# Layer norm in a graph network on one core: variance by one product of ones with the squares, inverse deviation as exp(-0.5 ln)

## The diff under test

The variance becomes one product of an all-ones 128x128 matrix with the squares: every partition gets the sum over the features for each of the chunk's nodes. ScalarE forms Ln(sum/128 + eps) from PSUM over the whole chunk and then Exp(-0.5 x) in place; VectorE multiplies that with the centred values straight from their PSUM bank. The 1/128 column products, the reciprocal, the diagonal, the spreading product and the copy of the centred values go. A bank of centred values is free for the next centring product when the multiplication has read it (before: when the copy had). In layer 0 both norms of chunk c-1 are hooked into chunk c, and the drain behind layer 0 has one norm less. The buffers of the final sigmoid move.

```diff
-    norm_sq, norm_dev, norm_diag = (buf[2], buf[5]), (buf[3], buf[6]), (buf[4], buf[7])
+    norm_sq, norm_rstd = (buf[2], buf[5]), (buf[3], buf[6])
...
-    DRAIN0 = "C c m0 V v m1 m2 S s m3 m4 C V S m5 m6".split()
+    DRAIN0 = "m0 c m1 v m2 s m3 m4 C V S m5 m6".split()
...
             def centered(norm, u):
                 st, n, c = norm
-                wait_if(pe, dev_ready[st], n)
+                wait_if(pe, normed[st], n)
                 pe.matmul(gate[2 * st][:, 0:CWS[c]], center[:], u, start=True, stop=True).then_inc(center_done[st], 1)
 
             def variance(norm):
 
                 st, n, c = norm
-                sw = CWS[c] // 4
                 pe.wait_ge(sq_ready[st], n + 1)
-                wait_if(pe, normed[st], n)
-                for i in range(4):
-                    last = pe.matmul(gate[2 * st + 1][0:sw, i:i + 1], norm_sq[st][:, sw * i:sw * (i + 1)], mean[:],
-                                     start=True, stop=True)
-                last.then_inc(var_done[st], 1)
-
-            def spread(norm):
-
-                st, n, c = norm
-                sw = CWS[c] // 4
-                pe.wait_ge(diag_ready[st], n + 1)
-                pe.matmul(gate[2 * st + 1][:, 0:CWS[c]], ones[0:sw, :], norm_diag[st][0:sw, 0:CWS[c]],
-                          start=True, stop=True).then_inc(spread_done[st], 1)
+                wait_if(pe, log_ready[st], n)
+                pe.matmul(gate[2 * st + 1][:, 0:CWS[c]], ones[:], norm_sq[st][:, 0:CWS[c]],
+                          start=True, stop=True).then_inc(var_done[st], 1)
...
             def hooks0(c):
-
-                hooks = {}
-                if c >= 2:
-                    hooks.update({1: [lambda: second_center(0, c - 2)], 5: [lambda: variance(norm1(0, c - 2))],
-                                  15: [lambda: spread(norm1(0, c - 2))]})
-                if c >= 1:
-                    hooks.update({4: [lambda: first_center(c - 1)], 9: [lambda: variance(norm0(c - 1))],
-                                  17: [lambda: spread(norm0(c - 1))]})
-                return hooks
+                return {} if c == 0 else {4: [lambda: first_center(c - 1)], 8: [lambda: variance(norm0(c - 1))],
+                                          19: [lambda: second_center(0, c - 1)], 23: [lambda: variance(norm1(0, c - 1))]}
...
-                                          at[1]: [lambda: variance(norm1(app, c - 1))],
-                                          at[2]: [lambda: spread(norm1(app, c - 1))]}
+                                          at[1]: [lambda: variance(norm1(app, c - 1))]}
...
-            def deviation(norm):
+            def inverse_deviation(norm):
                 st, n, c = norm
-                sw = CWS[c] // 4
+                rstd = norm_rstd[st][:, 0:CWS[c]]
                 act.wait_ge(var_done[st], n + 1)
-                wait_if(act, rstd_ready[st], n)
-                act.activation(small[0:sw, st, 0, :], gate[2 * st + 1][0:sw, 0:4], ACT.Sqrt,
-                               bias=epsc[0:sw, 0:1]).then_inc(std_ready[st], 1)
-
-            def keep(norm):
-
-                st, n, c = norm
                 wait_if(act, normed[st], n)
-                act.activation(norm_dev[st][:, 0:CWS[c]], gate[2 * st][:, 0:CWS[c]], ACT.Copy).then_inc(dev_ready[st], 1)
+                act.activation(rstd, gate[2 * st + 1][:, 0:CWS[c]], ACT.Ln, bias=epsc[:, 0:1],
+                               scale=1.0 / 128).then_inc(log_ready[st], 1)
+                act.wait_ge(log_ready[st], n + 1)
+                act.activation(rstd, rstd, ACT.Exp, scale=-0.5).then_inc(rstd_ready[st], 1)
...
-            for c in range(1, NC):
-                norms = ([norm1(0, c - 2)] if c >= 2 else []) + [norm0(c - 1)]
-                for part in (square, deviation, keep):
-                    for norm in norms:
-                        part(norm)
-                gelu(c - 1)
+            for c in range(NC - 1):
+                square(norm0(c))
+                inverse_deviation(norm0(c))
+                gelu(c)
+                square(norm1(0, c))
+                inverse_deviation(norm1(0, c))
...
-            def diagonal(norm):
-                st, n, c = norm
-                sw = CWS[c] // 4
-                dve.wait_ge(std_ready[st], n + 1)
-                wait_if(dve, diag_ready[st], n)
-                wait_if(dve, spread_done[st], n)
-                dve.reciprocal(small[0:sw, st, 1, :], small[0:sw, st, 0, :]).then_inc(rstd_ready[st], 1)
-                dve.wait_ge(rstd_ready[st], n + 1)
-                dve.tensor_tensor(norm_diag[st][0:sw, 0:CWS[c]].rearrange("p (i d) -> p i d", i=4),
-                                  ident[0:sw, 0:sw].unsqueeze(1).to_broadcast([sw, 4, sw]),
-                                  small[0:sw, st, 1, :].unsqueeze(2).to_broadcast([sw, 4, sw]),
-                                  ALU.mult).then_inc(diag_ready[st], 1)
-
             def normalised(norm, to):
                 st, n, c = norm
-                dve.wait_ge(dev_ready[st], n + 1)
-                dve.wait_ge(spread_done[st], n + 1)
-                dve.tensor_tensor(to, gate[2 * st + 1][:, 0:CWS[c]], norm_dev[st][:, 0:CWS[c]],
+                dve.wait_ge(rstd_ready[st], n + 1)
+                dve.tensor_tensor(to, gate[2 * st][:, 0:CWS[c]], norm_rstd[st][:, 0:CWS[c]],
...
-            for c in range(1, NC):
-                before0(c - 1)
-                if c >= 2:
-                    diagonal(norm1(0, c - 2))
-                diagonal(norm0(c - 1))
-                if c >= 2:
-                    normalised(norm1(0, c - 2), cols(hT, c - 2))
-                normalised(norm0(c - 1), va[(c - 1) % 2][:, 0:CWS[c - 1]])
-                residual0(c - 1)
+            for c in range(NC):
+                before0(c)
+                if c >= 1:
+                    normalised(norm1(0, c - 1), cols(hT, c - 1))
+                if c == NC - 1:
+                    break
+                normalised(norm0(c), va[c % 2][:, 0:CWS[c]])
+                residual0(c)
...
             await_h(dve, "dec", NC - 1)
             for c in range(NC):
-                diagonal(norm_last(c))
-                if c >= 1:
-                    normalised(norm_last(c - 1), cols(hT, c - 1))
-            normalised(norm_last(NC - 1), cols(hT, NC - 1))
+                normalised(norm_last(c), cols(hT, c))
```

More of the change, by code:

```diff
@@ L823, in layers @@
     buf = [sb(f"chunk{i}", [128, CMAX], F32) for i in range(10)]
-    small = sb("small", [CMAX // 4, 2, 2, 4], F32)
     rd = buf[0:2]
     esum = buf[2:4]
-    norm_sq, norm_dev, norm_diag = (buf[2], buf[5]), (buf[3], buf[6]), (buf[4], buf[7])
+    norm_sq, norm_rstd = (buf[2], buf[5]), (buf[3], buf[6])
     va = buf[8:10]
     v1, v2, res = buf[8], buf[9], buf[4]
-    hid, sigm = buf[8:10], buf[6:8] + buf[0:2]
+    hid, sigm = buf[8:10], [buf[4], buf[7]] + buf[0:2]
     agg16, h16 = ([b[:].bitcast(F16).rearrange("p (h d) -> p h d", h=2) for b in bs] for bs in (buf[0:2], buf[6:8]))
@@ L864, in pair @@
         return [sem(name + "0"), sem(name + "1")]
-    center_done, sq_ready, dev_ready, var_done = pair("center_done"), pair("sq_ready"), pair("dev_ready"), pair("var_done")
-    std_ready, rstd_ready, diag_ready = pair("std_ready"), pair("rstd_ready"), pair("diag_ready")
-    spread_done, normed = pair("spread_done"), pair("normed")
+    center_done, sq_ready, var_done = pair("center_done"), pair("sq_ready"), pair("var_done")
+    log_ready, rstd_ready, normed = pair("log_ready"), pair("rstd_ready"), pair("normed")
     h_ready = sem("h_ready")
@@ L1064, in drain @@
             def drain(app, order, rhs, version):
-                left = [NC - 2, NC - 1] if order is DRAIN0 else [NC - 1]
-                seen = {}
                 for part in order:
@@ L1071, in drain @@
                         continue
-                    c = NC - 1 if part.islower() else left[seen.get(part, 0)]
-                    seen[part] = seen.get(part, 0) + 1
+                    c = NC - 1
                     norm = norm0(c) if part.islower() else norm1(app - 1, c)
@@ L1080, in drain @@
                         variance(norm)
-                    else:
-                        spread(norm)
             drain(1, DRAIN0, w("L1_gnn_W1_0"), "x1")
@@ L1106, in _ @@
             for c in range(NC):
-                neighbours(2, c, hooks1(2, c, (14, 18, 24)), lambda: own(2, c))
+                neighbours(2, c, hooks1(2, c, (13, 18)), lambda: own(2, c))
             drain(3, DRAIN, w("L2_gnn_W_neigh"), "x2")
@@ L1115, in _ @@
             for c in range(NC):
-                neighbours(3, c, {**hooks1(3, c, (7, 12, 17)), 20: [lambda: own2(c)]})
+                neighbours(3, c, {**hooks1(3, c, (7, 11)), 20: [lambda: own2(c)]})
             def step_message(t, g):
@@ L1138, in _ @@
             enc1(1)
-            spread(norm1(3, NC - 1))
             await_h(pe, "x3", NC - 1)
@@ L1218, in _ @@
                 variance(norm_last(c))
-                if c >= 1:
-                    spread(norm_last(c - 1))
```

(16 more changed lines are left out.)

## The computation

```python
def _layernorm(x, axis=-1, eps=1e-05):
    m = jnp.mean(x, axis=axis, keepdims=True)
    v = jnp.var(x, axis=axis, keepdims=True)
    return (x - m) / jnp.sqrt(v + eps)
...
def _L0_gnn_ref(x, src, dst, W, b, gamma, beta):
    h = x @ W
    agg = jax.ops.segment_sum(h[src], dst, num_segments=n_nodes)
    ...
    out = agg / deg[:, None] + b
    out = out + x
    ...
    ln = (out - mean) * jax.lax.rsqrt(var + LN_EPS) * gamma + beta
    return jax.nn.gelu(ln, approximate=False)
...
x = _layernorm(x + _L0_gnn_ref(x, src, dst, ...), axis=-1)
x = _layernorm(x + _L1_gnn_ref(x, edge_attr_128, src, dst, ...), axis=-1)
x = _layernorm(x + _L2_gnn_ref(x, src, dst, ...), axis=-1)
x = _layernorm(x + _L3_gnn_ref(x, edge_index, ...), axis=-1)
```

## Baseline

| what | value |
|---|---|
| time, median of 3 runs (lowest to highest) | 1119.8 us (1113.54 to 1124.21) |
| the profiled execution: its time, its span | 1121.25 us, 1118.8 us |
| granted TensorE clock, mean of the span | 0.961 |
| PE busy (matmuls) | 1031.7 us, 92% |
| PEld busy (weight loads, overlapping PE) | 653.6 us, 58% |
| DVE (VectorE) busy | 469.5 us, 42% |
| ACT (ScalarE) busy | 333.0 us, 30% |
| chain that ended last, by engine | PE 79%, DVE 3%, ACT 1%, issue 1% |
| a VectorE operation on one chunk of 400 columns | 0.57 us |

### Its profile

How to read it: one execution, slowest core, us unless ns; L and a number is a source line. 1 busy time by engine, 2 the same in 40 slices (tenths; PEclk the granted TensorE clock), 3 DMA queues, 4 the chain that set the end, 5 groups by cost and what they waited for, 6 DMA issues and landing times.

```text
span 1118.8 us, 18023 instructions
## 1 busy us (share of the span) xinstructions
PE 1031.7 (92%) x7176; PEld 653.6 (58%) x7176; DVE 469.5 (42%) x833; ACT 333.0 (30%) x714; POOL 61.2 (5%) x105
## 2 busy tenths in 40 slices
PE   4667678999899999989989999999999999999988
PEld 3455564666555656655656556556655655655555
DVE  7688872334233343432222334334333434434343
ACT  2466663445100111110124223222322322312252
POOL 5422221000000000000000000000000000000000
PEclk8899988999899999989999999999999999999995
DMA  5698953010211112100200000000000000000011
GB/s 175 206 273 260 286 161 92 23 44 23 51 35 38 37 55 56 33 16 15 58 21 1 1 1 1 0 0 0 0 0 0 0 0 0 0 1 1 1 58 58
DMA packets 36452, 58.19 MB, mean 52 GB/s; under 512 B 6673, under 2 KB 18947, under 8 KB 36388
## 3 DMA queue, kind: packets, MB, share of 16 engines
q1 hardware_dynamic: 31940, 51.23, 15.4%
q0 software_dynamic: 3296, 2.90, 0.9%
q10 hardware_dynamic: 1152, 3.19, 0.9%
HBM read 50.45 MB, written 6.43 MB: 51 GB/s over the span
## 4 chain that ended last, share of the span: by engine, by line
PE 79%; DVE 3%; issue 1%; ACT 1%; DVEq 0%; ACTq 0%
PE acc L1009 26%; PE acc L1010 25%; PE g L1151 11%; PE g L1019 3%; PE g L1037 3%; PE g L1028 2%; PE g L1094 2%; PE m L179 1%; PE acc L179 1%; PE acc L1007 1%; PE acc L1095 1%; PE g L1130 1%; PE acc L1196 0%; PE g L1113 0%; PE g L1124 0%
## 5 line engine op out<-in xcount | busy, mean ns | idle before, releaser
L1009 PE MATMUL acc<-adj,msg 128*128 128x400 f16 (+1 forms) x1728 | 566.7, 331 | 2.5 <-PEq L676 2.5
L1010 PE MATMUL acc<-adj,msg 128*128 128x400 f16 (+1 forms) x1728 | 566.4, 330 | 0.0
L1009 PEld LDWEIGHTS acc<-adj,msg 128*128 128x128 f16 x1728 | 171.0, 99 | 126.6 <-issue 7.0
L1010 PEld LDWEIGHTS acc<-adj,msg 128*128 128x128 f16 x1728 | 169.4, 98 | 128.3 <-issue 18.6
L1151 PE MATMUL g<-chunk,wT 128*128 128x400 f16 (+1 forms) x720 | 131.4, 329 | 0.0
L1544 DVE SCALAR_TENSOR_TENSOR chunk<-g,vec,chunk 128x400 f32<-128x400 f32 (+1 forms) x40 | 25.0, 624 | 177.0 <-ACT chunk L1330 177.0
L1151 PEld LDWEIGHTS g<-chunk,wT 128*128 128x128 f16 x720 | 70.3, 98 | 48.2 <-issue 0.2
L1232 ACT ACTIVATE chunk<-g 128x400 f32<-128x400 f32 (+1 forms) x40 | 19.8, 496 | 179.1 <-PE g L1019 179.1
L1413 DVE TENSOR_TENSOR chunk<-acc,chunk 128x400 f32<-128x400 f32 (+1 forms) x32 | 18.1, 565 | 120.9 <-PE acc L1095 75.8
L1330 ACT ACTIVATE chunk<-g,gbias 128x400 f32<-128x400 f32 (+1 forms) x40 | 23.4, 586 | 151.7 <-PE g L1151 151.7
L551 PE MATMUL g<-adj,hots 128*32 128x128 f32 x1000 | 38.7, 298 | 26.1 <-DMA adj<-in_attr_dram 25.6
(11 more groups left out here) (168 smaller groups left out, 1143.6 us busy)
## 6 DMA issues: line engine op xcount, KB each, us to landing
adj<-in_attr_dram SPq DMA_DIRECT2D x125, 256.0 KB, 4.2
chunk<-inverse_degrees SPq DMA_DIRECT2D x28, 200.0 KB, 3.3
x_transposed<-hT SPq DMA_DIRECT2D x14, 200.0 KB, 3.1
chunk<-edge_sums_transposed SPq DMA_DIRECT2D x14, 200.0 KB, 3.5
edge_sums_transposed<-hots POOLq DMA_DIRECT2D x31, 50.0 KB, 4.1
chunk<-x_transposed SPq DMA_DIRECT2D x7, 200.0 KB, 2.4
msg<-x_transposed SPq DMA_DIRECT2D x7, 200.0 KB, 3.9
out_dram<-hT SPq DMA_DIRECT2D x7, 200.0 KB, 1.9
```

The source lines that it names most:

```text
L1009: pe.matmul(acc[b][:, 0:CWS[c]], msg[:, s, 0, :], rhs, start=(s == 0), stop=False)
L1010: pe.matmul(acc[b][:, 0:CWS[c]], msg[:, s, 1, :], rhs, start=False, stop=False)
```

## On the chip

Slower: a run takes 2.1% more time than it did.

The kernel became slower: 1144.14 us median (1140.85 to 1145.03) against 1119.4 us, ratio 1.021, 95% interval 1.0176 to 1.0244. The profiled execution spans 1142.1 us.

The account below looks back on a forecast made before the run. TensorE was taken to bound the kernel where the change acts; -18 (variance matmuls) + 5 (layer 0 waits) - 2 (drains) + 3.5 (last norms) = -11.5 us, predicting 1109 us, range 1099 to 1132.

Parts of the forecast that it names:

- the likeliest case: Whole kernel: one table set holds both Ln and Exp, as the Trainium skill names, without an added load per norm; 1109 us.
- the way to slower: Every norm's chain: Ln and Exp need different tables, one more load of 1.28 us each; near 1132 us, slower 0.27.
- two-table case: One more load in each norm's chain: layer 0 about 12 us more, the tail 10 us more, ending near 1132 us.
- The bank held until the multiplication: Last eight norms: the centre of chunk c+2 waits for chunk c's multiplication; 6.5 us lost, some 3 back, so 3.5 us.
- The ring: Last norms' cycle: products of 1.33 and 1.54 us, two activations, a multiplication of 0.57 us and signals; about 4.9 us.
- The saving on TensorE: 28 norms in saturated stages: eight small variance matmuls of 0.65 us go from each, 18 us saved.
- 5 us forecast: Layer 0, both norms within one chunk: TensorE waits for them twice, about 0.7 us a chunk, 5 us lost.

## Looking back

### Why the prediction was wrong

**The main cause.** The change was slower because Ln and Exp were each given their own activation table: 80 loads of 1.28 us in the 40 norms, one of each pair between Ln and Exp in the chain that TensorE waits for. With nothing changed but one table that holds both functions, loaded once and kept until the next gelu or sigmoid (10 loads in place of 80), the kernel took 1108.1 us instead of 1144.1 us and was about 1% faster than the kernel before (ratio 0.990, interval 0.983 to 0.996).

**The step that failed: which table would be loaded.** The prediction took 1109 us for the likeliest case (its sum gives 1108.3), in which Ln and Exp come from one table and the loads cost nothing, and named two tables as the way to slower, together with what spoke for it in the kernel before: a Copy loading a table that the Sigmoid behind it had to replace. The two loads (L188 is the Copy, L1330 the Sigmoid):

```profile
596.84 1.28 ACT L188 ACT_TABLE_LOAD   x1
...
611.11 1.28 ACT L1330 ACT_TABLE_LOAD   x1 [4.63 <-PE g L1151]
```

They were the better evidence and got too small a chance (0.27 for slower). The Trainium skill, "ScalarE: Activation LUTs", "Table sets: the hidden batching unit", says that Ln followed by Exp needs one load, since one set has both. The trace of the change has two for each pair (40 at Ln, 40 at Exp); one was reached only where the load of that set was written by hand. The set existing does not mean that it is chosen. The Trainium skill, "ScalarE activation tables: per-element evaluation and per-set limits", section "Table sets in the compiler and the runtime", says that the back end places the loads per block, greedily by the longest run. By that rule the Ln and the Exp of a norm, if they stand in one block, would have shared a load here, and the trace contradicts it.

**The size of the two-table case** was forecast at 1132 us, measured 1144.1: 22 us expected above the one-table case, 36.0 measured between the medians. By stretches of the two traces, whose spans lie 38.4 us apart, with two tables against one:

| | expected | measured |
|---|---|---|
| layer 0 with its drain | 12 | 15.5 (110.9 - 95.4) |
| drains behind layers 1 and 2, and their sums | 0 | 7.6 (2.5 + 5.1) |
| last norms | 10 | 16.3 (49.3 - 33.0) |

In layer 0 six chunks were 1.28 us longer, one load each; the last chunk cost 3.0 us and the drain 4.8 us more. Of the 3.0 us, 1.7 go with a lower clock in this one execution: the granted clock in that chunk was 0.88, and in the kernel with only the last norms changed, where layer 0 is the same and the clock there was 1.00, the chunk took 12.48 us and not 14.17 (TensorE busy 10.04 us for its 60 matmuls, 11.73 in the change). The drains behind layers 1 and 2 were left out of the forecast though the norms in them are a bare chain as well. There too the clock has a part: in the drain behind layer 2 and the encoder, 25.6 us with two tables and 21.4 with one, TensorE was busy 21.05 us for 84 matmuls at 0.87, and 17.79 us for the same 84 at 1.00.

In the last norms a cycle took 6.23 us with two tables and 3.54 us with one. Of the difference one load is 1.28 us; the rest, 1.4 us, is TensorE: the centring product held it for 1.46 us and the ones product took 1.54 us with two tables, 0.75 and 0.83 us with one. Where the products were slow with one table too, a cycle took 4.96 us, and with one load added that is 6.24. So the loads were priced rightly here (eight of 1.28 us are 10.2 us), and the other 6 us go with the clock. The granted clock of three such stretches (busy us of PE, PEld, DVE, ACT, POOL, then PEclk, DMA share, GB/s), the kernel before, the change and the change with one table:

```profile
1090.00:1112.00 22.00, 21.26 (x62) 12.81 (x61) 7.97 (x18) 5.97 (x17) 0.00 (x0) 0.50 0.13 47
```

```profile
1100.00:1136.00 36.00, 16.98 (x25) 6.68 (x24) 3.44 (x6) 23.65 (x30) 0.00 (x0) 0.55 0.09 32
```

```profile
1076.00:1100.00 24.00, 12.49 (x26) 4.79 (x24) 3.44 (x6) 9.21 (x19) 0.00 (x0) 0.80 0.16 60
```

The clock is near or at its lower level (1.2 of 2.4 GHz) in the first two and rose during the third. In the change TensorE waited 3.2 us or more for the multiplication in a cycle, with one table 1.95 us; but in the kernel before it was busy 21.26 of 22.0 us and the clock was low all the same, so the waits by themselves don't explain the clock. What raised it in the third stays open.

**The bank held until the multiplication.** The forecast for the last norms was a ring of products, Ln, Exp and multiplication, about 4.9 us at the lower clock. With one table the one cycle in which both products were slow was 4.96 us, as forecast; then the clock rose and the cycles took 3.54 us, so that this stretch ended 2.7 us shorter than before (33.0 against 35.7 us) and not 3.5 us longer. The ring was sized rightly at the lower clock; that the lower clock would last was wrong. How often it rises isn't shown: the trace is that of the fastest of four executions, with a mean granted clock of 0.968 where the others had 0.958 to 0.962. So the 1108.1 us with one table, close to the 1109 us forecast for that case, owe something to chance. The forecast also took 3.81 us for one norm of before; two chunks of 400 nodes lay 4.05 us apart, and 3.81 us is what the prediction read from the pair with the narrow last chunk. With the copy of the centred values put back for these norms alone, and all loads in place, the stretch took 40.1 us instead of 49.3 in one run of 1131.1 us (the rest of the gain stands ahead of it, where nothing was changed): the held bank put ScalarE's loads and TensorE's products into one ring.

**The saving on TensorE.** The variance as one product was to save 0.65 us in each norm of the saturated stages. In layer 2 a chunk went from 11.0 to 10.36 us, with two tables as with one: that term holds. In the second application of layer 1, the one with norms in it, a chunk went only from 12.30 to 11.86 us. The 0.2 us that are missing stand at the centring product: from the matmul ahead of it to the one behind it 1.03 us, 0.84 before, since VectorE finished its operand only at 404.82 us and the product started at 404.88. Layer 0 with one table is 4.9 us shorter than before; TensorE's waits for the residual there, drain included, were 3.3 us and for the operands of the first centring product 0.7 us, against 5 us forecast.

**Not the order in layer 0.** Both norms of layer 0 within one chunk looked like a second cause. With the old order put back and all loads kept, the kernel took 1153.5 us: five loads in a chunk made a string of 10 us on ScalarE from the square to the gelu, TensorE waited for the residual behind the gelu as it does in the new order, and the drain with one norm more took 25.1 us instead of 18.6. With the new order kept and one table for both functions, layer 0 took 95.4 us, against 100.3 us before the change, so the new order alone doesn't make it slow.

### What to carry to other kernels

Count the table loads of a new pair of activations in the trace or the program, not by whether some table holds both functions; where they share one, name it in a load of its own. An engine at 30% busy is not free: what counts is how many of its operations stand between two products of a bank. And a drain or a tail is a bare chain, so a load between two dependent steps isn't hidden there (last norms: a cycle of 6.23 us with two tables, 3.54 us with one, of which one load is 1.28 us).

### What the runs showed of the hardware

A load holds ScalarE for 1.28 us and the activation behind it starts 0.01 to 0.02 us later (1114.87 + 1.28, Exp at 1116.16). From the end of Ln to Exp that is 1.31 us, and 0.03 us where no load stands between (1086.94 to 1086.97). The Trainium skill, "ScalarE: Activation LUTs", "What ACT_TABLE_LOAD costs", counts about 2.66 us for a switch with a drain, for which these rows show 1.28 us and no second half. Not expected: in the last norms TensorE was busy 21.26 of 22.0 us at a granted clock of 0.50 in the kernel before, and 12.49 of 24.0 us at 0.80 in the changed kernel with one table. Why the clock stayed low in the first stays open.
